# Forming every scan input as a product with a diagonal in a fused decoder layer

**Profiler page.** The page is one execution under the profiler, slowest core; times in us unless marked ns, Lnnn a source line. Parts: engine busy times, 40 slices in busy tenths (PEclk is TensorE's granted clock), DMA queues, the critical chain, the costliest instruction groups (busy, mean ns, idle before and its releaser), DMA issues.

```text
span 97.1 us, 1461 instructions; the slowest of 8 cores (94.5 to 97.1 us)
## 1 busy us (share of the span) xinstructions
PE 77.3 (80%) x492; PEld 65.4 (67%) x492; DVE 75.7 (78%) x128; ACT 62.2 (64%) x142; POOL 64.1 (66%) x61
## 2 busy tenths in 40 slices
PE   5959359999839999888899999988499519729870
PEld 5848127466239989677799999977288219629630
DVE  4450994679866888999996999999963699999731
ACT  5368759369659999999999999992023415030230
POOL 6283899103983677599999699999990094927300
PEclk9999999999995899999999999999999995885999
DMA  2689600001398942000000000000000000000011
GB/s 73 131 199 270 230 9 0 0 7 45 68 298 311 305 109 65 0 0 0 7 3 0 0 0 7 0 0 0 0 0 0 0 0 7 0 0 0 0 54 54
DMA packets 4167, 5.47 MB, mean 56 GB/s; under 512 B 432, under 2 KB 3392, under 8 KB 4032
## 3 DMA queue, kind: packets, MB, share of 16 engines
q1 hardware_dynamic: 4016, 5.24, 19.1%
q10 hardware_dynamic: 144, 0.13, 0.4%
HBM read 5.10 MB, written 0.28 MB: 55 GB/s over the span
## 4 chain that ended last, share of the span: by engine, by line
PE 44%; DVE 30%; DMA 9%; issue 5%; POOL 4%; SPq 3%; ACT 1%; DVEq 0%; POOLq 0%
DVE state L766 15%; PE psum L304 11%; PE psum L317 9%; DMA w_gate<-in_proj_w 9%; PE psum L307 5%; PE psum L289 3%; POOL dtu L969 2%; PE psum L496 2%; PE psum L330 2%; PE psum L365 2%; PE psum L359 2%; PE psum L441 2%; POOL early L982 1%; DVE soft L736 1%; PE psum L371 1%
## 5 line engine op out<-in xcount | busy, mean ns | idle before, releaser
L982 POOL TENSOR_TENSOR state<-state,c_rep 128x1024 f32<-128x1024 f32 (+1 forms) x17 | 34.1, 2016 | 5.5 <-DVE state L766 5.3
L766 DVE TENSOR_TENSOR_SCAN state<-decay,psum 128x1024 f32<-128x1024 f32 (+1 forms) x19 | 34.4, 1828 | 2.7 <-ACT decay L575 1.1
L575 ACT ACTIVATE decay<-dt,A_neg 128x254 f32<-128x254 f32 x64 | 27.2, 499 | 0.9 <-DVE dt L741 0.9
L304 PE MATMUL psum<-diag_b,dtuT 128*128 128x128 f32 x120 | 21.5, 299 | 0.0
L304 PEld LDWEIGHTS psum<-diag_b,dtuT 128*128 128x128 f32 x120 | 18.6, 209 | 0.2
L317 PE MATMUL psum<-ident,state 128*128 128x128 f32 x120 | 15.9, 274 | 2.2 <-DVE state L818 1.2
L317 PEld LDWEIGHTS psum<-ident,state 128*128 128x128 f32 x120 | 13.5, 141 | 3.2 <-POOL state L982 1.7
L307 PE MATMUL psum<-ident,scan_in 128*128 128x128 f32 x60 | 14.4, 278 | 1.3 <-DVE state L766 1.3
L289 PE MATMUL psum<-ones 128*128 128x128 f32 x56 | 11.8, 396 | 1.0 <-DVE eps L679 1.0
L289 PEld LDWEIGHTS psum<-ones 128*128 128x128 f32 x56 | 11.4, 310 | 1.0 <-DVE eps L679 1.0
L514 ACT ACTIVATE scan_in<-dtuT,b_col 128x512 f32<-128x512 f32 x15 | 10.7, 717 | 0.2 <-PE psum L304 0.2
(11 more groups left out here) (129 smaller groups left out, 131.9 us busy)
## 6 DMA issues: line engine op xcount, KB each, us to landing
c_rep<-c_rows SPq DMA_DIRECT2D x1, 1152.0 KB, 11.9
w_hid<-in_proj_w SPq DMA_DIRECT2D x2, 256.0 KB, 5.6
w_gate<-in_proj_w SPq DMA_DIRECT2D x1, 512.0 KB, 9.0
c_rep<-c_rows SPq DMA_DIRECT2D x1, 512.0 KB, 7.1
w_out<-out_proj_w SPq DMA_DIRECT2D x1, 512.0 KB, 13.6
w_x<-x_proj_w SPq DMA_DIRECT2D x1, 320.0 KB, 8.1
w_ffn<-ffn_wT SPq DMA_DIRECT2D x1, 256.0 KB, 7.2
w_dt<-dt_proj_w SPq DMA_DIRECT2D x1, 256.0 KB, 8.3
```

Source lines behind the costliest of these rows:

```text
L304: last = nc.tensor.matmul(to, dtuT[:, b, cols], diag_b[:, (made - 1) % DIAGS, :], start=True, stop=True)
L575: nc.scalar.activation(to, dt[:, m, :].rearrange("p (b t) -> p b t", b=NB)[:, :, 1:T], ACT.Exp, scale=A_neg[:, m, n:n + 1]).then_inc(decay ...
L766: nc.vector.tensor_tensor_scan(unit_states(k), by.rearrange("p c t -> p (c t)"), source, 0.0, ALU.mult, ALU.add).then_inc(scan_ok, 1)
L982: nc.gpsimd.tensor_tensor(s, s, cs, ALU.mult).then_inc(prod_ok, 1)
```

**Old kernel.**

| | before |
|---|---|
| time, median of 3 runs | 100.04 us |
| span of the profiled execution, slowest core (core 4) | 97.1 us |
| TensorE busy | 77.3 us (80%) |
| VectorE busy | 75.7 us (78%) |
| ScalarE busy | 62.2 us (64%) |
| GpSimd busy | 64.1 us (66%) |
| scans (L766), 19 | 34.4 us busy |
| scaled copies (L514), 15 | 10.7 us busy |
| products with diagonals (L304), 120 matmul records | 21.5 us busy |
| transposes in fills (L307), 60 matmul records | 14.4 us busy |
| diagonals on VectorE (L810) and on ScalarE (L520) | 13 of 261 ns, 2 of 390 ns (medians) |

**Task.**

```python
dt = softplus(dt_in @ dt_proj_w + dt_proj_b); A = -exp(A_log)
def step(state, xs):
    dt_t, B_t, C_t, u_t = xs
    dA = exp(dt_t[:, :, None] * A[None])
    state = state * dA + (dt_t * u_t)[:, :, None] * B_t[:, None, :]
    y_t = einsum('bin,bn->bi', state, C_t)
    return state, y_t
```

**Change tried.** Every fill is now a product with a diagonal. The buffers of scaled copies go; the diagonals get eight buffers in place of four. ScalarE makes the diagonals of n=1 (both batch rows) and of batch row 0 from n=3 on, 15 in all; VectorE makes those of n=2 and of batch row 1 from n=3 on, 15 in all. ScalarE makes all its diagonals ahead of the decays of the tail units.

```diff
-RING, DECAYS, STATES, INPUTS, DIAGS = 2, 6, 6, 4, 4
+RING, DECAYS, STATES, DIAGS = 2, 6, 6, 8
...
-    by_diagonal = [(n, b) for n in range(1, NSTATE) for b in range(NB) if n < SPLIT or b == 1 and n < NSTATE - 2]
-    by_act = [(n, b) for n in range(1, NSTATE - 2) for b in range(NB) if (n, b) not in by_diagonal]
-    by_act += [(n, b) for b in range(NB) for n in (NSTATE - 2, NSTATE - 1)]
+    diagonals = [(n, b) for n in range(1, NSTATE) for b in range(NB)]
+    diags_act = [i for i, (n, b) in enumerate(diagonals) if n == 1 or n >= SPLIT and b == 0]
+    diags_dve = [i for i in range(len(diagonals)) if i not in diags_act]
...
-                    if (n, b) in by_diagonal:
-                        made = by_diagonal.index((n, b)) + 1
-                        pe.wait_ge(diag_act, made) if made <= DIAGS_ACT else pe.wait_ge(diag_dve, made - DIAGS_ACT)
-                        last = nc.tensor.matmul(to, dtuT[:, b, cols], diag_b[:, (made - 1) % DIAGS, :], start=True, stop=True)
+                    d = diagonals.index((n, b))
+                    if d in diags_act:
+                        pe.wait_ge(diag_act, diags_act.index(d) + 1)
                     else:
-                        pe.wait_ge(in_act, by_act.index((n, b)) + 1)
-                        last = nc.tensor.transpose(to, scan_in[:, by_act.index((n, b)) % INPUTS, cols], ident[:, :])
+                        pe.wait_ge(diag_dve, diags_dve.index(d) + 1)
+                    last = nc.tensor.matmul(to, dtuT[:, b, cols], diag_b[:, d % DIAGS, :], start=True, stop=True)
...
-            def scan_input(i):
-
-                n, b = by_act[i]
-                if i >= INPUTS:
-                    act.wait_ge(ring_ok, last_unit_of[by_act[i - INPUTS][0]] + 1 - RING_FROM)
-                nc.scalar.activation(scan_in[:, i % INPUTS, :], dtuT[:, b, :], ACT.Copy,
-                                     scale=b_col[:, b, n:n + 1]).then_inc(in_act, 1)
-
             def diagonal(i):
-                n, b = by_diagonal[i]
+                d = diags_act[i]
+                n, b = diagonals[d]
+                if d >= DIAGS:
+                    act.wait_ge(ring_ok, last_unit_of[diagonals[d - DIAGS][0]] + 1 - RING_FROM)
                 act.wait_ge(b_ok, 1)
-                nc.scalar.activation(diag_b[:, i % DIAGS, :], ident[:, :], ACT.Copy, scale=b_col[:, b, n:n + 1]).then_inc(diag_act, 1)
+                nc.scalar.activation(diag_b[:, d % DIAGS, :], ident[:, :], ACT.Copy, scale=b_col[:, b, n:n + 1]).then_inc(diag_act, 1)
...
-                while ahead < len(by_act) - 2 and by_act[ahead][0] <= needed:
-                    scan_input(ahead)
+                while ahead < len(diags_act) and diagonals[diags_act[ahead]][0] <= needed:
+                    diagonal(ahead)
                     ahead += 1
```

More of the change, by code:

```diff
@@ L74, in build_decoder @@
     last_unit_of = {n: max(k for k, u in enumerate(units) if n in [c[0] for c in u]) for n in range(NSTATE)}
-    by_diagonal = [(n, b) for n in range(1, NSTATE) for b in range(NB) if n < SPLIT or b == 1 and n < NSTATE - 2]
-    by_act = [(n, b) for n in range(1, NSTATE - 2) for b in range(NB) if (n, b) not in by_diagonal]
-    by_act += [(n, b) for b in range(NB) for n in (NSTATE - 2, NSTATE - 1)]
-    DIAGS_ACT = NB
-    assert DIAGS_ACT <= DIAGS
+    diagonals = [(n, b) for n in range(1, NSTATE) for b in range(NB)]
+    diags_act = [i for i, (n, b) in enumerate(diagonals) if n == 1 or n >= SPLIT and b == 0]
+    diags_dve = [i for i in range(len(diagonals)) if i not in diags_act]
+    DIAGS_FIRST = NB
+    assert DIAGS_FIRST <= DIAGS
     POOL_BLOCK = 1
@@ L137, in build_decoder @@
         b_col = sb("b_col", [P, NB, NSTATE])
-        scan_in = sb("scan_in", [P, INPUTS, INTER])
         diag_b = sb("diag_b", [P, DIAGS, P])
@@ L216, in build_decoder @@
         gate_mm, gate_pre, gate_ok = sem("gate_mm"), sem("gate_pre"), sem("gate_ok")
-        in_early, in_act, diag_act, diag_dve = sem("in_early"), sem("in_act"), sem("diag_act"), sem("diag_dve")
+        in_early, diag_act, diag_dve = sem("in_early"), sem("diag_act"), sem("diag_dve")
         decay_ok, ring_ok, scan_ok, prod_ok, sum_ok = (sem("decay_ok"), sem("ring_ok"), sem("scan_ok"), sem("prod_ok"),
@@ L601, in _ @@
                     nc.scalar.activation(c_rep[:, 0, :], psum[:, 3, 0:TOK], ACT.Copy).then_inc(c0_ok, 1)
-                    for i in range(DIAGS_ACT):
+                    for i in range(DIAGS_FIRST):
                         diagonal(i)
@@ L617, in _ @@
             decays(RING_FROM + 1)
-            ahead = 0
-            act.wait_ge(dtuT_ok, 2)
+            ahead = DIAGS_FIRST
             for k in range(RING_FROM + 2, TAIL_FROM):
@@ L629, in _ @@
                 tail_decays(m)
-            for i in range(ahead, len(by_act)):
-                scan_input(i)
+            for i in range(ahead, len(diags_act)):
+                diagonal(i)
             nc.scalar.preload_act_table_set(SILU_TABLES)
@@ L801, in _ @@
             nc.vector.tensor_copy(gate[:, 1, :], psum[:, 1, :]).then_inc(gate_pre, 1)
-            ahead = DIAGS_ACT
+            ahead = 0
             for k in range(RING_FROM, UNITS):
                 needed = max(n for n, _ in units[min(k + 1, UNITS - 1)])
[L805 to L808, removed]
+                while ahead < len(diags_dve) and diagonals[diags_dve[ahead]][0] <= needed:
+                    d = diags_dve[ahead]
+                    n, b = diagonals[d]
+                    if d >= DIAGS:
+                        dve.wait_ge(ring_ok, last_unit_of[diagonals[d - DIAGS][0]] + 1 - RING_FROM)
                     dve.wait_ge(b_ok, 1)
-                    nc.vector.tensor_scalar(diag_b[:, ahead % DIAGS, :], ident[:, :], b_col[:, b, n:n + 1], None,
+                    nc.vector.tensor_scalar(diag_b[:, d % DIAGS, :], ident[:, :], b_col[:, b, n:n + 1], None,
                                             ALU.mult).then_inc(diag_dve, 1)
```

**Forecast.** Three engines run nearly level from about 37 to 64 us; TensorE, at 2.63 us a unit against VectorE's 2.37, becomes the bound. +0.4 (n=3), +0.87 (n=9) and +1.2 (n=10 to 13) give +2.5 us: 102.5 us, range 101.3 to 103.6.

**Outcome.** Change in run time: +4.8%.

The changed kernel takes 104.91 us where the kernel before takes 100.06, 4.85 us more. This median counts one execution of 438.42 us, described next; the ratio, 1.048 with a 95% interval of 1.043 to 1.053, is that of the other three (104.56 to 105.08 us). The kernel is slower, as forecast, but by about 4.8 us instead of 2.5, and outside the range. In some executions, of the kernel before too, the cores of one die or of both show a granted clock of about 0.80 and take several us longer, so those are compared with nothing here, and stretches are read on cores with a clock of 0.91 or more.

What follows compares the result with a forecast made beforehand.

Steps and rivals of the forecast that it cites:

- A fill grows from 1.33 to 1.77 us, fill and sums from 2.2 to 2.63: TensorE, per unit: a fill of eight blocks goes from 12 to 16 records; with 8 summing records, 2.63 us against VectorE's 2.37.
- The scan for n=3 comes 0.4 us later: VectorE's scan for n=3, at 37.49 us, follows its fill at once, so the longer fill adds about 0.4 us.
- From n=4 to n=8 nothing is lost: Scans for n=4 to n=8: TensorE sums little there, so its extra work fits under the scans.
- Two longer fills ahead of the scan for n=9 cost 0.87 us: After 24 summing records, the fills of n=8 and n=9 both stand ahead of the scan for n=9: +0.87 us.
- From n=10 to n=13 TensorE sets the pace: 1.2 us: Scans for n=10 to 13: 2.63 against 2.37 us, four times 0.26, plus 0.15 at the end: +1.2 us.
- The doubled tail fills hide: TensorE's tail fills double from 16 to 32 records but should hide behind the scans.
- ScalarE's relief is off the path: About 37 to 64 us: ScalarE's work per index halves, 718 ns to about 390, but VectorE hardly waits for it.
- The way to a faster time, a hidden backlog of ScalarE: Full ScalarE causes VectorE's waits (0.78, 0.3, 0.7 us), TensorE's extra fits into gaps: about 98.8 us; chance of faster 0.05.
- VectorE's two more diagonals fall into its waits: VectorE makes two more diagonals, which fall into its waits for TensorE; nothing added to the sum.

**Where the prediction was right and where it failed.**

The main cause: the 4.5 us by which the stretch of the scans grew (from VectorE's second scan for n=2 to its first gating product) have two parts. 2.54 us are TensorE's: a true fp32 product leaves two matmul records, a transpose one, at the same 0.11 us a record, and with only the 60 transposes replaced by products in the kernel before, the stretch went from 34.62 to 37.16 us. 1.98 us are one instruction of VectorE, a second diagonal right behind another, 2.43 us long instead of 0.26, because GpSimd's product had begun 0.02 us ahead of it. With that diagonal moved to ScalarE the stretch fell from 39.14 to 37.16 us, and with the product held back until the diagonal was done, to 37.15 us. The prediction had the first part and not the second.

Point by point:

- *A fill grows from 1.33 to 1.77 us, fill and sums from 2.2 to 2.63.* Right: 1.79 and 2.66 us.
- *The scan for n=3 comes 0.4 us later, since its fill stands right before it.* Right: VectorE's wait grew from 0.34 to 0.73 us.
- *From n=4 to n=8 nothing is lost.* Right: these scans start 2.37 to 2.43 us apart, before and after.
- *Two longer fills ahead of the scan for n=9 cost 0.87 us.* Right: the wait grew by 0.86, from 0.78 to 1.64.
- *From n=10 to n=13 TensorE sets the pace: 1.2 us.* Right as TensorE's part: with the slow diagonal removed, the scans are 2.66 or 2.67 us apart and the four steps together are 1.3 us longer than before. With the 0.4 us at n=3 and the 0.86 at n=9 that makes up the 2.54 us.
- *The doubled tail fills hide.* Right: true products alone, with those fills, cost 2.54 us and no more.
- *ScalarE's relief is off the path.* Right as far as the runs reach: with TensorE's longer fills, the stretch is 37.16 us with scaled copies on ScalarE and with diagonals in their place. The way to a faster time, a hidden backlog of ScalarE, did not show: the waits of VectorE grew with ScalarE relieved. No run relieved ScalarE without loading TensorE, so what that would be worth in the kernel before is not shown.
- *VectorE's two more diagonals fall into its waits.* Wrong, and this is the step that failed. The sum put them at nothing. The single diagonals of the units before take 0.25 to 0.31 us because each starts right at the end of a scan, about 0.16 us ahead of GpSimd's product. The second of two starts behind the product. It lasted as long as the product, 2.43 us, and the scan for n=13 came 4.73 us after the one before instead of 2.66.

The Trainium skill has the rule, in "SBUF — State Buffer", section "SBUF: two separate sides": VectorE and GpSimd share a pair of ports as an exclusive lock, taken for a whole instruction by whichever starts first, if VectorE's instruction is in a 2-port performance mode, or reads two SBUF inputs while GpSimd's reads SBUF. This trace agrees: the second diagonal (fp32, SBUF to SBUF) took 2.43 us behind the start of a product of 2.36, and 0.28 once the product waited, while the scans, with one input in PSUM, kept to 2.27 to 2.29 us beside the same products. The runs show who waits for whom; the port itself, and the mode of the diagonal, no record shows.

Could the rows of before have told? The hazard was in them: diagonals of 0.25 to 0.31 us at the end of a scan, and GpSimd's products back to back. One pair of diagonals was there too, for n=2, and it stayed short. The kernel before, core 3 (the second diagonal alone, then GpSimd's product):

```profile
31.01 0.28 DVE L810 TENSOR_SCALAR diag_b<-ident,b_col 128x128 f32<-128x128 f32 x1
31.06 1.37 POOL L982 TENSOR_TENSOR state<-state,c_rep 128x512 f32<-128x512 f32 x1 [1.81 <-DVE state L766]
```

GpSimd had been idle for 1.81 us, and its product started 0.05 us behind the second diagonal; so here the diagonal went first, and the product took 1.37 us where the next one takes 1.27. A few hundredths of a us in the order of two starts decide between 0.28 and 2.43 us. The price of a second diagonal was to be read from GpSimd's timeline, not from VectorE's own mean.

**What to carry to other kernels.**

When a change adds an instruction to one of two engines that can lock each other out, cost it by what the other is doing at that moment: place the new work where the partner is idle, hold the partner back by its length (0.43 us more of GpSimd's waiting bought back 1.99 us here), or give it to a third engine. For a wait of this kind look at the minimum, median and maximum of each group: a locked-out instruction counts as busy, shows no idle time and no releaser, and the chain of waits passes it by; here it ran on over TensorE.

Moving work off an engine that nobody waits for earned nothing here. What it put on TensorE was paid for: a true fp32 product costs two records for a transpose's one, 0.44 us more a unit, and TensorE had a slack of only 0.2 us a unit beside VectorE.

**What the runs showed that was not expected.**

- In the kernel before, a second diagonal added right behind the one for n=12, with nothing else changed, took 2.45 us and cost between 2.35 and 3.6 us, by core. 2.36 us of it are the same on every core. On core 3 GpSimd's first tail product then began 0.11 us before VectorE's own (a product with two SBUF inputs, 128x512), which took 1.71 us; in the kernel before GpSimd's began 0.22 us after it, and VectorE's took 0.80. So the delay from one lockout changed the order of a later pair and made another.
- In one execution of the changed kernel (438.42 us), TensorE of two of the eight cores took 0.66 us for each record of a fill instead of 0.11, and their spans were 436.6 us. Their mean clock is given as 1.000, but their pages have no line of the granted clock, so the clock is not ruled out. It did not recur in the three other executions of the changed kernel (104.56 to 105.08 us), and nothing here explains it.
